# A four-layer block on one core: the cross attention's weight fold as first stage, with buffers apart from the first attention's, and the first feed-forward norm in the attention's tail

## The diff under test

- The fold is the first stage on every engine. Its buffers lie above and between those of the attention; the query buffer QA and the key buffer KA lie apart from them, so they are cleared and set while the fold runs.
- Its results (kwH, kwL, kc, vw) are stored to HBM after the fold and loaded again once the attention has ended. ScalarE waits for the stores before the first attention's exponentials.
- The context, Wq and both feed-forward weights come transposed from the host, and the small column vectors as one array `cols`. The fold then has no transposes.
- ScalarE makes the fold's high halves, and VectorE subtracts; before, VectorE did both. The first norm of x is made group by group between the fold's products.
- GpSimd splits W_fc into its halves before the second batch's attention.
- The feed-forward's first statistics and Z are computed in the last head pair of the attention.

```diff
     def pe_fold(pe):
         bank, vw_bank = Ring(pe, fold_done, fold_read, FOLD_BANKS), Ring(pe, vwo_done, vwo_read, VWO_BANKS)
-        pe.wait_ge(proj_added, 2 * GT * PP)
-        pe.wait_ge(ctx_in, 16)
-        pe.wait_ge(fold_in, 16 * 4)
...
+        pe.wait_ge(wv_in, 32)
+        project_context(vw_bank, wv1)
+        pe.wait_ge(wo_in, 16)
+        for h in range(H1):
+            if h % 2 == 0:
+                pe.wait_ge(vwo_read, h // 2 + 1)
+            values_times_wo(0, h)
+        pe.wait_ge(wk_in, 16)
+        project_context(bank, wk1)
+        pe.wait_ge(wqT_in, 32)
         for c in range(FC):
             rhs = keysT[:, c, :, :, :].rearrange("p b a c -> p (b a c)")
-            pe.wait_ge(fold_read, 1 + FC // 2 + c + 1)
+            pe.wait_ge(fold_read, c + 1)
             for k in range(KC):
                 k0 = bank.to_fill()
                 bank.filled(pe.matmul(PS[:, k0, 0:2 * B * C], wqT[:, c, k * P:k * P + P], rhs, start=True, stop=True))
             k0 = bank.to_fill()
             bank.filled(pe.matmul(PS[0:33, k0, 0:2 * B * C], bqz[:, c, :], rhs, start=True, stop=True))
...
+        for h in range(H1):
+            values_times_wo(1, h)
+        pe.wait_ge(vwo_read, FC + B * H1)
+        pe.wait_ge(fold_read, FC + 3 * FC)
...
     def act_fold(act):
...
+        copy_rows(0)
+        for c in range(FC):
+            at = slice(2 * C * c, 2 * C * c + 2 * C)
+            for k in range(KC + 1):
...
+                if k < KC:
+                    act.activation(kwH0[:, k, :, at], product, ACT.Copy).then_inc(fold_high, 1)
+                else:
+                    act.activation(kc0[:, :, at], product[0:33], ACT.Copy).then_inc(fold_high, 1)
+        act.wait_ge(vw_out, 16)
+        copy_rows(1)
...
     def dve_fold(dve):
...
         for c in range(FC):
...
             for k in range(KC):
+                dve.wait_ge(fold_high, 3 * c + k + 1)
                 k0 = bank.to_read()
...
-                own.add(dve.tensor_copy(kwH[:, k, :, cols], product))
-                own.wait()
-                bank.read(dve.tensor_tensor(kwL[:, k, :, cols], product, kwH[:, k, :, cols].bitcast(F32), ALU.subtract))
+                bank.read(dve.tensor_tensor(kwL0[:, k, :, at], product, kwH0[:, k, :, at].bitcast(F32), ALU.subtract))
...
+            if c % 2 == 1:
+                dve_norm(dve, own, [c // 2], c == FC - 1)
...
+    def sp_loads(sp):
...
+        sp.dma_start(ctxT[:], t["ctxT"]).then_inc(wv_in, 16)
+        sp.dma_start(wv1[:], t["L1_xattn_Wv"].rearrange("(k p) n -> p k n", p=P)).then_inc(wv_in, 16)
+        sp.dma_start(wo1[:], t["L1_xattn_Wo"].rearrange("(c p) n -> p c n", p=P)).then_inc(wo_in, 16)
+        sp.dma_start(wk1[:], t["L1_xattn_Wk"].rearrange("(k p) n -> p k n", p=P)).then_inc(wk_in, 16)
+        sp.dma_start(bqz[:], t["bqz"]).then_inc(wqT_in, 16)
+        sp.dma_start(wqT[:], t["wqT"]).then_inc(wqT_in, 16)
+        for g in range(NG):
+            load_x(g)
...
+    def sp_spill(sp):
...
+        rows_out_of(0)
+        sp.wait_ge(fold_read, FC + 3 * FC)
+        sp.dma_start(t["kwH_rows"], kwH0[:].bitcast(F32)).then_inc(spilled, 16)
+        sp.dma_start(t["kwL_rows"], kwL0[:].bitcast(F32)).then_inc(spilled, 16)
+        sp.dma_start(t["kc_rows"], kc0[:].bitcast(F32)).then_inc(spilled, 16)
+        rows_out_of(1)
+        sp.wait_ge(spilled, 48)
+        sp.wait_ge(vw_out, 16 * B)
+        sp.dma_start(wfc[:], t["wfcT"]).then_inc(ffn_in, 16)
+        sp.dma_start(wprojT[:], t["wprojT"]).then_inc(ffn_in, 16)
+
+    def pool_wfc(pool):
+        pool.wait_ge(ffn_in, 32)
+        pool.tensor_copy(wfcH[:], wfc[:]).then_inc(wfc_split, 1)
+        pool.wait_ge(wfc_split, 1)
+        pool.tensor_tensor(wfcL[:], wfc[:], wfcH[:].bitcast(F32), ALU.subtract).then_inc(wfc_split, 1)
+
+    def pool_refill(pool):
+        pool.dma_start(kwH[:], t["kwH_rows"]).then_inc(kw_in, 16)
+        pool.dma_start(kwL[:], t["kwL_rows"]).then_inc(kw_in, 16)
+        pool.dma_start(kc[:], t["kc_rows"]).then_inc(kw_in, 16)
...
     def dve_attend(dve, b):
...
+                if b == B - 1 and j == PAIRS0 - 1 and c == 5:
+                    ffn_stats(dve, 0)
...
             sum_rest(j)
+        if b == B - 1:
+            ffn_z(dve, 0)
         reciprocals(PAIRS0 - 1)
...
     def _(pool):
...
-        pool.memset(QA[:].bitcast(F32), 0.0).then_inc(rows_set, 1)
-        pool.memset(KA[:].bitcast(F32), 0.0).then_inc(rows_set, 1)
...
+        pool.memset(QA[:].bitcast(F32), 0.0).then_inc(rows_set, 1)
+        pool.memset(KA[:].bitcast(F32), 0.0).then_inc(rows_set, 1)
+        pool_rows(pool)
+        pool_consts(pool)
         pool_norm(pool)
...
     def _(act):
...
+        act_fold(act)
         act.wait_ge(gam_scaled, 1)
         for b in range(B):
             act_project(act, b)
+            if b == 0:
+                act.wait_ge(spilled, 48)
+                act.wait_ge(vw_out, 16 * B)
             act_attend(act, b)
-        act_fold(act)
...
     def _(dve):
-        dve_norm(dve)
...
+        dve.memset(keysT[:].rearrange("p c b a n -> p (c b a n)"), 0.0).then_inc(zeroed, 1)
         dve.wait_ge(rows_set, 4)
         dve.memset(QA[MASKROW:MASKROW + 1].bitcast(F32), 1.0).then_inc(rows_set, 1)
         dve.memset(KA[SHIFT:SHIFT + GT].bitcast(F32), 1.0).then_inc(rows_set, 1)
...
+        dve_fold(dve)
```

More of the change, by code:

```diff
@@ L13 @@
+import itertools
 from contextlib import ExitStack
@@ L53 @@
 SHIFT = 96
+COLUMNS = dict(lnlg=KC, lnlb=KC, lnxg=KC, lnxb=KC, qgam=1, kgam=1, bk1=FC, bv1=FC, leg=KC, leb=KC, b1=E * FC)
+NCOL = sum(COLUMNS.values())
 LN_EPS = 1e-5
@@ L127, in layers_kernel, with __init__, take @@
     ctx = ExitStack()
-    floats = {}
     def sb(where, name, shape, dt=F32):
-        floats[id(where)] = floats.get(id(where), 0) + 8 * -(-int(np.prod(shape[1:])) // 8)
         return where.enter_context(nc.sbuf_tensor(name, shape, dt))
+    class Region:
+        def __init__(self, at):
+            self.at = at
+        def take(self, name, shape, dt=F32):
+            place = ExitStack()
+            if self.at:
+                place.enter_context(nc.sbuf_tensor(f"under_{name}", [P, self.at], F32))
+            tensor = place.enter_context(nc.sbuf_tensor(name, shape, dt))
+            place.close()
+            self.at += 8 * -(-int(np.prod(shape[1:])) // 8)
+            return tensor
     sem = lambda name: ctx.enter_context(nc.semaphore(name))
@@ L159, in layers_kernel @@
     rsg = sb(ctx, "rsg", [P, GT])
-    bq1 = sb(ctx, "bq1", [P, FC])
-    bk1 = sb(ctx, "bk1", [P, FC])
-    bv1 = sb(ctx, "bv1", [P, FC])
+    cols = sb(ctx, "cols", [P, NCOL])
+    starts = dict(zip(COLUMNS, itertools.accumulate([0] + list(COLUMNS.values()))))
+    column = lambda name: cols[:, starts[name]:starts[name] + COLUMNS[name]]
+    lnlg, lnlb, lnxg, lnxb, qgam, kgam, bk1, bv1, leg, leb = (column(n) for n in list(COLUMNS)[:-1])
+    b1f = column("b1")
     LG = sb(ctx, "LG", [P, NT, E])
@@ L321, in layers_kernel @@
-    (g_zT_low, fold_own, stats_ready, rstd_ready, pool_own, root_in, root_out, z_ready, zT_done, lnT_ready, qkv_done, v_done, v_ready, sq_ready,
+    scratch = sb(ctx, "scratch", [P, 8])
+    FOLD_TOP, TOP, MIDDLE, CROSS_LOW = 27520, 36904, 19456, 16384
+    att = Region(0)
+    QA = att.take("QA", [P, BG, H0, GN], F32R)
+    KA = att.take("KA", [P, H0, KPAD], F32R)
+    FOLD_LOW = att.at
+    QB = att.take("QB", [P, BG, H0, GN], F32R)
+    KB = att.take("KB", [P, H0, KPAD], F32R)
+    V = att.take("V", [P, KT, H0, E0])
@@ new lines, in layers_kernel @@
+    FOLD_LOW_END = att.at
+    NM = att.take("NM", [P, 2, 2, SHIFT + GT], F32R)
+    identr = att.take("identr", [P, P], F32R)
+    blocks = att.take("blocks", [P, GT, P])
+    onecol = att.take("onecol", [P, 1])
+    wqkv = att.take("wqkv", [P, KC, 3 * D])
+    wout = att.take("wout", [P, H0, D])
+    boutb = att.take("boutb", [P, D])
+    masku = att.take("masku", [P, B, C], U8)
+    ssum = att.take("ssum", [P, 2, 2 * H0])
+    rms2 = att.take("rms2", [P, 2, 2 * H0])
+    rrms = att.take("rrms", [P, 2, 2 * H0])
@@ new lines, in layers_kernel @@
+    rl = att.take("rl", [P, 2, 2, GT])
+    project = Region(att.at)
+    lnT = project.take("lnT", [P, KC, GN])
+    sq = project.take("sq", [P, 2, 2 * D])
+    qk2 = project.take("qk2", [P, 2, 2 * H0, 2, E0])
+    assert project.at <= FOLD_TOP
+    EB = 4
+    EX = att.take("EX", [P, EB, 2, GN])
+    sumP = att.take("sumP", [P, 2, GN])
+    sumD = att.take("sumD", [P, 2, GN])
+    OT = att.take("OT", [P, 2, GN])
+    assert att.at <= TOP
+    fold = Region(FOLD_LOW)
+    wv1 = fold.take("wv1", [P, KC, F])
@@ new lines, in layers_kernel @@
+    wk1 = fold.take("wk1", [P, KC, F])
+    wqT = fold.take("wqT", [P, FC, D])
+    wo1 = fold.take("wo1", [P, FC, D])
+    keysT = fold.take("keysT", [P, FC, B, 2, C])
+    assert fold.at <= FOLD_LOW_END
+    fold = Region(FOLD_TOP)
+    valsT = fold.take("valsT", [P, FC, B, C])
+    ctxT = fold.take("ctxT", [P, KC, B, C])
+    bqz = fold.take("bqz", [P, FC, 33])
```

(204 more changed lines are left out.)

286 lines of the change are left out of this document (57 added, 229 removed).

## The computation

```python
x = x + tanh(g_xattn[0]) * L0_xattn(ctx, layernorm(x), mask, ...)   # 4 heads of 64, keys = context and x, rmsnorm of q and k
x = x + tanh(g_ffn[0])   * L0_ffn(layernorm(x), W_fc, W_proj)       # square(relu(x W_fc^T)) W_proj^T, then 5 spike steps
x = x + tanh(g_xattn[1]) * L1_xattn(layernorm(x), ctx, ctx, ...)    # 16 heads of 64, keys = 77 context rows
x = x + tanh(g_ffn[1])   * L1_ffn(layernorm(x), ...)                # top 1 of 8 experts, 256 -> 1024 -> 256

# L1_xattn
q = query @ Wq + bq; k = key @ Wk + bk; v = value @ Wv + bv         # to 16 heads
out = softmax(q k^T / 8) v                                          # per head
out = out @ Wo + bo + residual                                      # then a layernorm
```

## Baseline

| | us |
|---|---|
| median of 3 runs | 1005.05 |
| lowest and highest | 1003.82, 1009.14 |
| profiled execution, time | 1005.96 |
| profiled execution, span | 1004.2 |
| TensorE busy | 874.3 (87%) |
| VectorE busy | 571.3 (57%) |
| ScalarE busy | 293.9 (29%) |
| GpSimd busy | 314.8 (31%) |
| chain that ended last | TensorE 70%, VectorE 17%, ScalarE 4%, issue 4%, DMA 2% |

### Its profile

How to read it: one execution, slowest core, us unless ns; L and a number is a source line. 1 busy time by engine, 2 the same in 40 slices (tenths; PEclk the granted TensorE clock), 3 DMA queues, 4 the chain that set the end, 5 groups by cost and what they waited for, 6 DMA issues and landing times.

```text
span 1004.2 us, 13014 instructions
## 1 busy us (share of the span) xinstructions
PE 874.3 (87%) x4258; PEld 643.5 (64%) x4259; DVE 571.3 (57%) x1141; ACT 293.9 (29%) x624; POOL 314.8 (31%) x333
## 2 busy tenths in 40 slices
PE   0676999978589999797899979999999779999996
PEld 0444465535355555554788767777777679999995
DVE  5576555445765564595245467899888542333332
ACT  0361332414514234112444303222323103222220
POOL 7343443413433444100001102444443331222221
PEclk9995997978958799796899989999999779999999
DMA  8500000000000000203300037000000037455430
GB/s 235 82 1 0 1 1 1 1 0 1 0 1 0 2 0 1 82 3 116 103 0 0 1 101 240 11 11 11 12 16 11 30 106 266 170 173 192 166 110 8
DMA packets 45449, 56.83 MB, mean 57 GB/s; under 512 B 16159, under 2 KB 36861, under 8 KB 45277
## 3 DMA queue, kind: packets, MB, share of 16 engines
q1 hardware_dynamic: 29419, 50.97, 14.9%
q0 software_dynamic: 2272, 5.12, 1.9%
q10 hardware_dynamic: 13714, 0.19, 1.0%
HBM read 49.54 MB, written 7.64 MB: 57 GB/s over the span
## 4 chain that ended last, share of the span: by engine, by line
PE 70%; DVE 17%; ACT 4%; issue 4%; DMA 2%; POOL 1%; ACTq 1%; DVEq 0%; SPq 0%; POOLq 0%
PE PS L1751 8%; PE PS L1739 8%; PE PS L631 7%; PE PS L1119 6%; PE PS L992 6%; PE PS L1137 5%; PE PS L980 5%; PE PS L622 4%; PE PS L602 4%; DVE NM L701 3%; PE PS L623 3%; PE PS L655 2%; PE PS L567 2%; PE PS L1121 2%; PE PS L641 2%
## 5 line engine op out<-in xcount | busy, mean ns | idle before, releaser
L805 ACT ACTIVATE EX<-PS 128x512 f32<-128x512 f32 x144 | 79.4, 594 | 173.0 <-PE PS L623 170.5
L701 DVE TENSOR_REDUCE NM<-PS 128x1 fp32r<-128x1101 f32 x64 | 82.7, 1303 | 73.4 <-PE PS L602 73.4
L788 POOL TENSOR_TENSOR sumP<-sumP,EX 128x1024 f32<-128x1024 f32 x32 | 75.8, 2367 | 42.1 <-ACT EX L805 41.1
L1739 PEld LDWEIGHTS PS<-xeT,w 128*128 128x128 f32 x736 | 85.6, 192 | 3.5 <-DMA w<-in_L_ffn_W 1.2
L1739 PE MATMUL PS<-xeT,w 128*128 128x128 f32 x736 | 86.1, 275 | 2.0 <-DMA w<-in_L_ffn_W 1.0
L1751 PE MATMUL PS<-w,heT 128*128 x368 | 83.3, 379 | 1.3 <-DVE oe L1677 1.3
L631 PE MATMUL PS<-EX,V 128*64 128x512 f32 (+1 forms) x288 | 75.2, 640 | 0.0
L1751 PEld LDWEIGHTS PS<-w,heT 128*128 128x128 f32 x368 | 68.1, 190 | 10.0 <-issue 1.7
L1137 PE MATMUL PS<-vw,pcT 128*128 128x256 f32 (+1 forms) x320 | 73.1, 383 | 1.2 <-ACT pcT L1328 1.2
L622 PE MATMUL PS<-QA,KA 100*128 100x512 f32 x144 | 70.1, 487 | 1.3 <-ACT EX L805 1.2
L1137 PEld LDWEIGHTS PS<-vw,pcT 128*128 128x128 f32 (+1 forms) x320 | 59.6, 190 | 8.9 <-issue 1.3
(11 more groups left out here) (271 smaller groups left out, 1611.6 us busy)
## 6 DMA issues: line engine op xcount, KB each, us to landing
w<-in_L_ffn_W SPq DMA_DIRECT2D x31, 1024.0 KB, 5.1
vw_rows<-vwn SPq DMA_DIRECT2D x2, 1232.0 KB
vw<-vw_rows SPq DMA_DIRECT2D x2, 1152.0 KB, 5.8
XR<-in_x SPq DMA_DIRECT2D x4, 512.0 KB, 8.0
rows<-XR SPq DMA_DIRECT2D x16, 128.0 KB, 1.7
wk<-in_L_xattn_Wk SPq DMA_DIRECT2D x1, 1024.0 KB, 5.7
wv<-in_L_xattn_Wv SPq DMA_DIRECT2D x1, 1024.0 KB, 8.0
wq<-in_L_xattn_Wq SPq DMA_DIRECT2D x1, 1024.0 KB, 10.2
```

The costliest lines, as they stand in the source:

```text
L701: dve.tensor_reduce(NM[:, n % 2, t // GT, SHIFT + t % GT:SHIFT + t % GT + 1], PSf[:, 512 * at:512 * at + KEYS], AX.X, ALU.max, negate=True ...
L788: pool.tensor_tensor(sumP[:], before, EX[:, (KT * n + c) % EB, :, :], ALU.add).then_inc(pool_summed, 1)
L805: act.activation(EX[0:r, k % EB, i, :], PS[0:r, ST_AT + i, :], ACT.Exp).then_inc(exp_done, 1)
L1739: last = pe.matmul(PS[:, 1 + 2 * p + c // 4, c % 4 * P:c % 4 * P + P], w1[:, u, k, c * P:c * P + P], xeT[:, p, k, :], start=k == 0, stop=k ...
```

## Timing with the edit

New time over old: 0.9615, so faster.

The changed kernel takes 965.8 us (median of 4, 962.3 to 971.4), the kernel before 1004.4 us (median of 4). The ratio is 0.9615, interval 0.9554 to 0.9676: 3.9% faster. The profiled execution is the slowest of the four, 971.35 us with a span of 969.6 us and a mean granted clock of 0.917.

A forecast was written before the change was run, and what follows sets the result against it. The prediction took the chain to change twice: 54 us gained behind the attention, 22 us lost at the front, where VectorE sets the fold's end. Sum -32, so 1005 becomes 973; it predicted 974 us, range 966 to 985.

The forecast's parts named there:

- the end gives back 54.8 us, I count 54: Behind the attention: of 59.4 us only Z's turning and split, 4.6 us, remain; 54 counted, as Z may delay last rows.
- the projection starts at 52 us, a loss of 22: At the front: the fold, VectorE's part ending at 46 us plus 6.0 us of rows, delays the projection from 30.3 us.
- VectorE has the middle of the front: In the front fold: VectorE sets the end, with key items 6.0 us, subtractions 11.5 us and three statistics groups between.
- attention and projection should keep their lengths: Between front and attention's end: projection and attention stay as long as before, adding nothing to the sum.
- The slower outcome it named: At the front: fold waits for loads and spill, first exponential over 54 us late, some clock lost, 1012 us; slower chance 0.02.

## Review

### Why the prediction was near at both ends and 8 us off in the time

**The main cause.** The change takes the fold out from between the first attention and the feed-forward layer and pays for it partly at the front, where TensorE stood idle. Behind the attention 59.4 us of the chain became 4.6 us (54.8 us gained), and at the front 30.3 us became 51.7 us (21.4 us lost). Over all traces of the two kernels, front and end together were 89.7 and 90.2 us before and 56.3, 55.2 and 56.0 us after, 34.1 us less on average. That is most of the 38.6 us between the two medians.

**What of it is the move and what is less work.** With host-transposed weights, high halves on ScalarE, W_fc split on GpSimd and the norm in the attention's tail, but the fold still behind the attention, the kernel took 983.9 us, where the kernel before took 1006.3 beside it. (That variant also kept the old buffer layout, the small column vectors as single loads and the old order of loads.) Its stretch behind the attention was 43.7 us for 59.4, 15.7 us less; of that the norm's new place is about 5.0 us, as putting it back into the changed kernel showed. Moving that leaner fold then takes 39.1 us from behind the attention and adds 19.7 us at the front. So a fold and its turning of 43.7 us cost 19.7 us there, because the rest stands in time in which the core was loading, clearing and normalizing anyway. The move gives 19.4 us net, and the leaner work 14.0 us: 15.7 us behind the attention, less 1.7 us by which that variant's projection started later than the kernel before's (31.99 us for 30.26), for which no run isolates a cause. Together they are the 33.4 us between the two first traces' front and end. By medians the move is worth 18.2 us and the leaner work 22.4.

**The step "the end gives back 54.8 us, I count 54" held**: 54.8 us in the traces. Nothing was lost in the attention's tail to the statistics and Z: from its last pair of exponentials to its end it took 13.4 us before and 13.5 us after.

**The step "the projection starts at 52 us, a loss of 22" held in size (51.7, 50.6 and 51.4 us in three traces), but was reached by errors that cancel.** It let VectorE begin its fold at 20 us, after its writes of the query and key rows. In the trace those writes begin at 10.8 and 15.2 us and are off the chain. VectorE began at 22.7 us, when the wait for Wv (until 7.95 us), the value products (7.5 us), 16 rows (6.3 us) and the first key product were done on TensorE. It counted some 8 us for three groups of statistics, where about 6 us stood on the chain, and all 24 subtractions (11.5 us), where the last five, 2.3 us, ran beside TensorE's last products. And the last 16 rows, counted as 6.0 us by ScalarE's copies, took 7.4 us with TensorE's first products and the steps ahead of the projection. That VectorE has the middle of the front was right: with 24 casts more on it (high halves made by VectorE again) the projection started at 62.1 us, 10.4 us later, and the kernel took 980.1 us. The Trainium skill's page "Perfetto Trace Analysis", section "Optimizing Scalar/DVE Operations", says that where VectorE is saturated, giving some of its work to ScalarE may pay. This run agrees: taking the 24 casts from ScalarE and giving them back to VectorE cost 14.4 us by the median, 10.4 of them at the front.

**The step that failed was "attention and projection should keep their lengths", which put that stretch at nothing in the sum.** From the first projection to the attention's end the changed kernel's three traces have 389.2, 385.0 and 378.9 us, for the same number of products and VectorE time within 0.2 us. TensorE's busy time there was 333.4, 328.3 and 321.0 us, at mean clocks of 0.84, 0.85 and 0.87: the difference is how long TensorE was granted 1.2 instead of 2.4 GHz. (An estimate from the rows: 0.16 short of full over 389.2 us and 0.13 over 378.9 us are 125 and 99 us at the low level; half of the 26 us between them is 13 us, for 12.4 us of busy time.) The kernel before has 389.3 and 388.3 us in its two traces. The first trace after happened to have before's length, so its time is the nearest to the forecast (971.35 us), which is luck of that execution. The other executions do not, and the median of 965.8 us falls 8.2 us below the forecast of 974 and just below the 966 at which its range began. Of the 8.2 us, 1.0 is the forecast's margin over its own sum of 973, 0.6 the lower median of the kernel before (1004.4 for 1005), 2.1 the front and end (34.1 us for 32), and the 4.5 us that are left lie nearly all in this stretch. Over all executions the changed kernel averages 965.3 us (9 executions, standard deviation 3.1), the kernel before 1005.0 us (14, standard deviation 2.8), 39.6 us apart, while the stages outside that stretch sum to 614.9 and 614.0 us before and to 580.4, 579.3 and 580.0 us after, 34.5 us apart. So about 5 us of the gain belongs to this stretch on average, if the other stages keep these lengths in the executions without a trace. They need not: with the norm put back behind the attention, one trace had a cross attention 4.4 us longer, at a lower clock at its start.

**What stays open** is what causes those 5 us. Chance alone is a poor explanation: with 14 and 9 executions, the 39.6 us between the averages have a 95% interval of 36.9 to 42.4 us by their standard deviations, which leaves 2.4 to 7.9 us beyond the 34.5 of the traces. The rows show that the clock carries the difference between traces; why TensorE should be granted more in the changed kernel isn't known, and no run isolates it. The two further executions with a trace, 388.3 us before and 378.9 us after, fit a lasting effect, and alone would fit a stretch that varies by 10 us within one kernel, too. The move of the fold is a poor explanation: the variant with the fold left behind the attention ran 22.4 us under before by its median, while its stages outside that stretch are 15.7 us shorter (599.2 us for 614.9), so it seems to share the gain without the move, though its four executions spread over 12 us. The Trainium skill's page "TensorE: Matmul & The Clock Gate", section "What's actually happening", states that the clock has two levels and follows how busy TensorE has been, and that the point of the switch varies from run to run. The traces agree that one program's clock varies, with means of 0.84 and 0.87 in the same stretch; no run here shows which switches make up that difference.

**The slower outcome it named** (the first exponential held back by loads and stores, 1012 us) did not come. ScalarE had no wait for a store, and about 8 MB of stores and two feed-forward weights drained between the fold and about 76 us, while the first exponential came only at 119.3 us. In the kernel before it came at 99.0 us, so the delay was 20.3 us, where this outcome needed over 54.

### What to carry to other kernels

Work with constant operands in the middle of a chain is worth moving into the loading phase, but price both ends: here 39 us left the middle and 20 us came back at the front, net 19.4 us, while transposed inputs, a second engine for half the work on the fold's products, a weight split on GpSimd and a norm hidden in the tail of the stage before gave 14.0 us without any move. Before naming the engine that starts a moved stage, list for each engine what it must finish first; here it was TensorE's own first products and not the clearing. And where executions of one kernel differ by 9 us, as here through the clock, compare stages with the busy time and clock of the same stretch over several traces, and give the time a range that holds that spread.

### What the runs showed of the hardware that was not expected

- One stretch of one program, 1357 products on TensorE, took 378.9 to 389.2 us in three executions, with the busy times of VectorE, ScalarE and GpSimd each within 0.5 us from trace to trace and TensorE's busy time 321.0 to 333.4 us.
- TensorE's products at the very start, before which it had been idle for 8 us, have a granted clock of 1.00 for the whole fold (three stretches to 51.69 us). Yet the first 32 of them (Wv) took 419 ns each, where the 32 of the same shape with Wk took 297 ns; no run tells whether the first ones ran at the full clock. The 4.6 us behind the attention were at 0.50 in all three traces.
- Putting 11 MB of traffic more on the core (67.9 MB for 56.8) cost no time that a wait shows: from 52.5 to 60 us, with stores under way beside the projection, the DMA engines moved 406 GB/s.
